# Two 64-slot tiles in one pass of the first expert layer, later weight loads, time steps on GpSimd, another load order and more dummy matmuls

## The chip, the cores and the metric

The kernel runs on one core of one Trainium2 chip. The metric is the device time of one execution in microseconds (us); lower is better. The engines are named as the profile names them: PE (TensorE), DVE (VectorE), ACT (ScalarE), POOL (GpSimd) and SP (SyncE, which only issues transfers here).

## The reference

16 images of 3x96x96 pixels are cut into 576 patches of 768 values, and go through five residual steps of width 192:

```
h = tok(x)                          # rms norm, 768 -> 192, rms norm
h = h + ssm(layernorm(h))           # in-projection, conv of 4, dt = softplus(...), scan over time, gate, out-projection
h = h + moe0(layernorm(h))          # softmax router over 8 experts, the best one of each token
h = h + attention(layernorm(h))     # 12 heads of 16, 36 tokens an image
h = h + moe1(layernorm(h))          # shared expert + the best two of 8
# moe0, one token x of expert e:
#   (silu(x @ w1[e]) * (x @ w2[e])) @ w3[e], as bfloat16, times its largest probability; hidden size 512
# moe1: hidden size 768, gate and up limited to 10
```

How many tokens an expert of moe0 gets is only known at run time; the sum over the experts is 576.

## The kernel before

Every engine has a program of its own, written out by hand; semaphores with fixed counts (`wait_ge`) join them, and nothing is scheduled by a tool. All 576 tokens stay in SBUF.

**Start.** SP loads the weights and the patches in two layouts, `xT` (for the matmul, in two halves of the contraction) and `xtok` (for the sums of squares on ACT, in two halves of the tokens), in the order xT 0, xtok 0, xT 1, xtok 1. PE multiplies; DVE and ACT normalise by halves of 288 tokens; PE transposes (line 430) and runs the in-projection (`in_project`, line 417, the line of the helper that makes every matmul).

**Scan.** 24 units (`UNITS`) of two scans each. Per scan PE spreads the B rows into PSUM (`spread_b`), DVE multiplies them in place (`drive`, L1380) and scans (L1392); ACT makes the decay factors (L967); POOL multiplies the result by the C rows (L1214), and PE sums that over the states three units later. The time step dt of channel block c is made from softplus: DVE limits the argument (`low_steps`), ACT takes exp and ln (`ln_exp`) and copies the unlimited argument out (`keep_raw`), DVE takes the larger of the two (`steps_of`, L1362) and multiplies by x (L1365). Blocks 1 and 2, 576 columns each, are done by DVE between scans 4 and 5 and between scans 7 and 8.

**Expert layers.** `split` on POOL turns each expert's f32 weights into bfloat16 parts (L1161 for what is loaded whole, L1169 and L1170 for what passes through the two buffers `land`). `route` and `rank` on PE, then DVE's `slots`, give every token a row of the array `sorted`, in which each expert's tokens begin at a multiple of 128 rows; POOL scatters the rows there (`sort`, L1184). With 576 tokens and 8 experts that is at most 12 tiles of 128 rows. `tile_experts` writes each tile's expert number to `tei`; PE reads them into registers (L675) and addresses the weights by them. ACT loads two tiles ahead (L1003). A tile is two chunks of 256 hidden values. For a chunk PE runs 5 matmuls of 512 columns (`gate_up`), 4 transposes of the chunk two earlier (`turn_h`, L652) and 6 matmuls of 192 columns for the chunk three earlier (`down`); once a tile it transposes the next tile's rows (`turn_x`, L619). ACT (silu, L1049) and DVE (L1499, L1502, L1504) work between. Weighted rows go back by token with a scatter (`place`, L1197), then `back` is read and DVE adds it to h (L1601).

**Second layer's weights.** While the 12 tiles of moe0 run, SP issues the whole-loaded parts of six experts of moe1, one after each tile's transposes, and then `clear(1)`, the copy of blank rows into the second `sorted`. POOL splits seven of these experts during attention, then sorts for moe1, then splits two more.

**Dummy matmuls.** `warm(bank, n)` issues n products of the identity with itself, each two records in the profile.

## Time and profile before

| | us |
|---|---|
| median of 3 runs (523.65 to 527.52) | 523.73 |
| the profiled execution | 526.83 |
| its span, first to last instruction | 525.0 |
| PE busy, share of the span | 402.1, 77% |
| DVE busy | 379.4, 72% |
| POOL busy | 250.2, 48% |
| ACT busy | 217.5, 41% |

Start times in the profile count from the span's start. In brackets behind a row stands how long its engine was idle before it and what ended that. A run of like instructions is one row with its count. Line numbers are those of the kernel before.

### The profile page before, as it was taken

What the parts mean: (1) busy time and instruction counts of PE and PEld (TensorE: products, weight loads), DVE (VectorE), ACT (ScalarE), POOL (GpSimd) and SP (SyncE); (2) the same over time, 40 slices, a digit from 0 to 9 for tenths busy, and PEclk for the clock granted to TensorE, in tenths of its full rate; (3) what the DMA queues carried; (4) which work ended last, traced back from release to release, by engine and by line L of the source; (5) the groups of instructions that cost most, each with busy time, mean ns of one, the idle gap of its engine ahead of it and who ended that gap; (6) DMA issues with size and microseconds to landing.
All of it is one profiled execution on the core that took longest, in us unless ns stands there. A gap on an engine that the chain in (4) does not pass through costs nothing. (4 is left out here: it accounts for less than half of the span.)

```text
span 525.0 us, 8291 instructions
## 1 busy us (share of the span) xinstructions
PE 402.1 (77%) x2553; PEld 267.9 (51%) x2554; DVE 379.4 (72%) x856; ACT 217.5 (41%) x500; POOL 250.2 (48%) x183
## 2 busy tenths in 40 slices
PE   3779557867787752797692998887899999999880
PEld 3757334544464540354462863346756656666540
DVE  1365989999999760554382537998799999989882
ACT  2676745436531020344263451241345554555430
POOL 0039565999997003021024699996077811121110
PEclk9979777899899955898798899998899999999995
DMA  8956603021000002789313432260492331111003
GB/s 281 267 231 209 241 1 110 21 91 41 24 18 0 0 1 76 240 323 356 111 35 89 105 108 64 62 202 25 121 356 64 96 88 36 35 35 37 25 22 110
DMA packets 25777, 57.18 MB, mean 109 GB/s; under 512 B 4608, under 2 KB 14368, under 8 KB 25376
## 3 DMA queue, kind: packets, MB, share of 16 engines
q1 hardware_dynamic: 15152, 43.84, 25.2%
q10 hardware_dynamic: 8288, 8.12, 5.7%
q0 software_dynamic: 2304, 4.80, 2.8%
q8 instruction: 19, 0.31, 0.2%
q14 instruction: 14, 0.11, 0.1%
HBM read 50.10 MB, written 10.42 MB: 115 GB/s over the span
## 5 line engine op out<-in xcount | busy, mean ns | idle before, releaser
L417 PE MATMUL ps<-big 128*128 (+9 forms) x1409 | 268.8, 335 | 61.2 <-DVE big L1392 22.2
L417 PEld LDWEIGHTS ps<-big 128*128 128x128 bf16 (+4 forms) x1409 | 147.2, 117 | 144.2 <-issue 52.2
L1197 POOL DMA_INDIRECT by_token<-big,tag_to x28 | 27.9, 995 | 146.5 <-DVE big L1467 78.0
L1161 POOL TENSOR_TENSOR big<-big 128x1536 bf16<-128x1536 f32 (+3 forms) x34 | 71.7, 2110 | 17.4 <-DVE xn L1272 15.6
L1214 POOL TENSOR_TENSOR big<-big 128x1152 f32<-128x1152 f32 x23 | 60.8, 2642 | 21.0 <-DVE big L1392 15.2
L1392 DVE TENSOR_TENSOR_SCAN big<-big,ps 128x576 f32<-128x576 f32 x48 | 64.9, 1353 | 4.7 <-ACT big L967 0.6
L417 PE MATMUL ps<-big,ident 128*128 128x288 f32 x192 | 62.2, 454 | 1.2 <-DVE big L1426 1.2
L967 ACT ACTIVATE big<-big,negA 128x280 f32<-128x280 f32 x96 | 42.3, 518 | 32.9 <-DVE big L1392 31.0
L1018 ACT ACTIVATE big<-ps 128x512 bf16<-128x512 bf16 x87 | 51.8, 595 | 4.7 <-PE ps L652 4.7
L1049 ACT ACTIVATE ps<-ps 128x256 f32<-128x256 f32 x63 | 23.2, 368 | 65.1 <-PE ps L417 60.3
L1170 POOL TENSOR_TENSOR big<-land 64x768 bf16<-64x768 f32 (+1 forms) x34 | 43.0, 1266 | 2.8
L1502 DVE CAST big<-ps 128x256 bf16<-128x256 f32 x87 | 36.9, 424 | 8.4 <-PE ps L652 4.4
L417 PEld LDWEIGHTS ps<-big,ident 128*128 128x128 f32 x192 | 36.6, 209 | 8.8 <-DVE big L1426 1.6
L1184 POOL DMA_INDIRECT sorted<-big,slot x18 | 16.8, 931 | 47.3 <-DVE slot L1560 42.4
L1504 DVE TENSOR_TENSOR big<-ps,big 128x256 bf16<-128x256 f32 x87 | 36.9, 424 | 3.0
L1380 DVE TENSOR_TENSOR ps<-ps,big 128x576 f32<-128x576 f32 x48 | 35.8, 745 | 2.0 <-PE ps L417 1.8
L652 PE MATMUL ps<-identb,big 128*128 128x128 bf16 x348 | 34.6, 223 | 0.6 <-DVE big L1504 0.6
L652 PEld LDWEIGHTS ps<-identb,big 128*128 128x128 bf16 x348 | 25.7, 100 | 15.3 <-DVE big L1504 2.6
L619 PE MATMUL ps<-identb,big 128*128 128x128 bf16 x132 | 13.7, 230 | 25.7 <-DMA big<-sorted 25.7
L417 PE MATMUL ps<-xnT,big 96*128 96x288 f32 x96 | 26.6, 440 | 4.0 <-ACT xnT L879 4.0
L1007 ACT ACTIVATE big<-ps 128x512 bf16<-128x512 bf16 x33 | 19.6, 593 | 23.2 <-PE ps L619 23.1
L1496 DVE SCALAR_TENSOR_TENSOR ps<-ps,big 128x256 f32<-128x256 f32 x63 | 27.2, 432 | 2.2
(159 smaller groups left out, 433.3 us busy)
## 6 DMA issues: line engine op xcount, KB each, us to landing
big<-in_ex SPq DMA_DIRECT2D x9, 768.0 KB, 4.7
land<-in_ex SPq DMA_DIRECT2D x18, 384.0 KB, 3.1
big<-in_ex SPq DMA_DIRECT2D x9, 576.0 KB, 6.4
big<-in_ex SPq DMA_DIRECT2D x8, 512.0 KB, 4.7
land<-in_ex SPq DMA_DIRECT2D x16, 256.0 KB, 2.7
big<-sorted ACTq DMA_DIRECT2D x31, 129.0 KB, 2.1
big<-in_ex SPq DMA_DIRECT2D x8, 384.0 KB, 5.3
sorted<-in_blank SPq DMA_DIRECT2D x1, 2709.0 KB, 13.8
```

The lines of the kernel that those rows point to most:

```text
L417: return nc.tensor.matmul(o_, l, r, start=start, stop=stop)
L652: last = nc.tensor.transpose(b[:, k, :], t.hb[:, r, k // 2, (k % 2) * P:(k % 2 + 1) * P], identb[:, :])
L967: last = nc.scalar.activation(dA[:, u % DECAY, j, :].rearrange("p (b t) -> p b t", b=HB)[:, :, 1:S], half(dtb[:, c, :], hf).rearrange("p ( ...
L1018: nc.scalar.activation(t.hT[:, r].rearrange("p k m -> p (k m)"), ps[:, 2 + r, 0:CHUNK].bitcast(BF16), ACT.Copy).then_inc(sem(f"hT_done{L}" ...
L1161: link(PV.tensor_tensor(wpair[L][:, e, lo:hi, 0], wf32[L][:, e, lo:hi], wpair[L][:, e, lo:hi, 1], ALU.subtract))
L1170: PV.tensor_tensor(wflat[L][64:128, e, at:at + lay.b], f[64:128], high[64:128], ALU.subtract).then_inc(sem("land_used"), 1)
L1197: PV.indirect_dma_start(out=by_token[L], out_offset=bass.IndirectOffsetOnAxis(ap=tag_to[:, par:par + 1], axis=0), in_=tl[L].ot[:, par, :], ...
L1214: PV.tensor_tensor(w, w, Cb[:, q * QUAD:(q + 1) * QUAD, :], ALU.mult).then_inc(sem("prod_done"), 1)
L1380: V.tensor_tensor(dbx.rearrange("p (j t) -> p j t", j=2), dbx.rearrange("p (j t) -> p j t", j=2), x2, ALU.mult).then_inc(sem("dbx_done"), 1)
L1392: V.tensor_tensor_scan(work[:, u % WORK, j:j + 2].rearrange("p q t -> p (q t)"), dA[:, u % DECAY, j:j + 2].rearrange("p q t -> p (q t)"), ...
L1502: V.tensor_copy(t.hb[:, r, 0, :], up_ps).then_inc(sem(f"h_high{L}"), 1)
L1504: V.tensor_tensor(t.hb[:, r, 1, :], up_ps, t.hb[:, r, 0, :], ALU.subtract).then_inc(sem(f"h_split{L}"), 1)
```

## The change

1. Layer moe0 packs 64-slot half tiles in pairs. Tile n's slots 64 to 127 hold the first 64 tokens of expert n; its slots 0 to 63 hold a half tile of whatever tokens are over 64 in some expert, with that expert in the register. There are always 8 tiles. Each matmul with weights becomes two, for 64 slots each, into the same PSUM bank and other partitions. ACT loads a tile with two transfers of 64 rows. DVE has four small operations more in `slots`.
2. SP waits for the attention weights and for moe0's output before it loads any of moe1's whole parts; loads alternate with the pieces through `land`, and `clear(1)` stands among them.
3. dt of blocks 1 and 2: POOL adds ACT's excess, relu(argument - 30), to the softplus and multiplies by x. DVE loses both `steps_of` calls. The wait of DVE's `drive` on `dtx_made` is new.
4. `xtok` is loaded ahead of the second half of `xT`.
5. Dummy matmuls: 10 before the first transposes, 8 after them, 10 after the out-projection, 20 before moe0's first tile. PE's wait for the split weights moves from every tile to one place.

```diff
-        self.routed = (top * T + E * (SLOTS - 1)) // SLOTS
+        self.routed = max(E, top * T // HALF - 1) if paired else (top * T + E * (SLOTS - 1)) // SLOTS
...
-LAYERS = (Layer(512, 1, 0), Layer(768, 2, 1))
+LAYERS = (Layer(512, 1, 0, True), Layer(768, 2, 1, False))
...
-            for n in range(2):
+            def load_columns(n):
                 k = slice(n * (PK // 2), (n + 1) * (PK // 2))
                 sp.dma_start(xT[:, k, :], a["xT"][:, k, :]).then_inc(sem(f"ld_xT{n}"), 16)
+
+            load_columns(0)
+            for n in range(2):
                 m = slice(n * (NT // 2), (n + 1) * (NT // 2))
                 sp.dma_start(xtok[:, m, :], a["xtok"][:, m, :]).then_inc(sem(f"ld_xtok{n}"), 16)
+            load_columns(1)
...
-            for e in range(early):
-                sp.wait_ge(sem("tx_mm0"), e + 2)
-                load_whole(1, e)
-            clear(1)
+            sp.wait_ge(sem("ld_attn"), 112)
+            for n in range(2):
+                sp.wait_ge(sem(f"back0_{n}"), 16)
+            load_whole(1, 0)
             for e in range(early):
                 load_landing(1, e)
+                if e + 1 < early:
+                    load_whole(1, e + 1)
+                if e == 1:
+                    clear(1)
...
             pe.wait_ge(sem("ld_ident"), 16)
+            warm(7, 10)
...
                 if hf == 0:
+                    warm(7, 8)
                     pe.wait_ge(sem("ld_win"), 16)
...
             out_project(1, range(DC))
+            warm(3, 10)
...
+                def mm_slots(o_, x, e, n, weights, start, stop):
+                    if not lay.paired:
+                        return mm(o_, x, weights(e), start, stop)
+                    mm(o_[0:HALF], x[:, 0:HALF], weights(e), start, stop)
+                    return mm(o_[HALF:SLOTS], x[:, HALF:SLOTS], weights(n), start, stop)
...
                     for n in range(lay.tiles):
                         expert(n)
+                    warm(0, 20)
+                    pe.wait_ge(sem("land_used"), 2 * E)
...
-                    pe.wait_ge(sem("land_used"), 2 * e + 2 * (1 + L * E))
+                    if not lay.paired:
+                        pe.wait_ge(sem("land_used"), 2 * e + 2 * (1 + L * E))
...
+                    if lay.paired:
+                        for at, row in ((0, n * HALF), (HALF, (lay.tiles + n) * HALF)):
+                            act.dma_start(t.xt[at:at + HALF, par, :].bitcast(F32), xs_d[L][row:row + HALF]).then_inc(
+                                sem(f"ld_xt{L}_{par}"), 16)
+                        return
...
+            def steps_of(c):
+                pool.wait_ge(sem("dt_ln"), c + 2)
+                pool.wait_ge(sem("dt_over"), c)
+                dt = dt_part(c + 1)
+                PV.tensor_tensor(dt, dt, dtx[:, c, :], ALU.add).then_inc(sem("dt_pool"), 1)
+                pool.wait_ge(sem("dt_pool"), c)
+                PV.tensor_tensor(dtx[:, c, :], dt, xc[:, c, :], ALU.mult).then_inc(sem("dtx_made"), 1)
+
             for u in range(UNITS - 1):
                 hf, c, q = u // per_half, u // NQ % DC, u % NQ
+                if u == 0:
+                    steps_of(1)
+                if u == 3:
+                    steps_of(2)
...
-                if v == 4:
-                    steps_of(2)
                 if v == 5:
                     low_steps(3)
-                if v == 7:
-                    steps_of(3)
...
+                if lay.paired:
+                    link(V.tensor_tensor(move[:], first, start, ALU.add))
+                    link(V.tensor_scalar(move[:], move[:], -float(HALF), float((lay.tiles + E + 1) * HALF), ALU.mult,
+                                         ALU.add))
+                    link(V.scalar_tensor_tensor(rt[:, 1], rank_ps, float(HALF), bcast_e(move[:]), ALU.is_lt, ALU.mult))
+                    link(V.tensor_tensor(rt[:, 0], rt[:, 0], rt[:, 1], ALU.add))
```

PE in moe0, one chunk in the middle of the layer (`ISA` rows set addresses from the expert registers; L417 and L433 are the same helper, L652 and L682 the transposes of `turn_h`). Before:

```order
L417 ISA [waits h_split0]
L417 MATMUL ps<-big 128x512 x2
L417 ISA
L417 MATMUL ps<-big 128x512
L417 ISA
L417 MATMUL ps<-big 128x512 x2
L652 MATMUL ps<-identb,big 128x128 [waits h_split0]
L652 MATMUL ps<-identb,big 128x128 x3
```

After the change:

```order
L433 ISA [waits h_split0]
L433 MATMUL ps<-big 64x512 x4
L433 ISA
L433 MATMUL ps<-big 64x512 x2
L433 ISA
L433 MATMUL ps<-big 64x512 x4
L682 MATMUL ps<-identb,big 128x128 [waits h_split0]
L682 MATMUL ps<-identb,big 128x128 x3
```

The 5 matmuls of 128 slots are 10 of 64 slots, with as many address steps; the transposes stay whole, so that the output shape changes from 64 to 128 rows and back within each chunk.

SP behind the last pieces of moe0's weights. Before:

```order
L362 DMA land<-in_ex 128x512 [waits land_used] x4
L353 DMA big<-in_ex 128x1536 [waits tx_mm0]
L354 DMA big<-in_ex 128x1152
L353 DMA big<-in_ex 128x1536 [waits tx_mm0]
L354 DMA big<-in_ex 128x1152
```

After the change:

```order
L374 DMA land<-in_ex 128x512 [waits land_used] x4
L365 DMA big<-in_ex 128x1536 [waits back0_1,back0_0,ld_attn]
L366 DMA big<-in_ex 128x1152
L374 DMA land<-in_ex 128x768 [waits land_used] x2
L365 DMA big<-in_ex 128x1536
L366 DMA big<-in_ex 128x1152
L374 DMA land<-in_ex 128x768 [waits land_used] x2
L365 DMA big<-in_ex 128x1536
L366 DMA big<-in_ex 128x1152
L380 DMA sorted<-in_blank 48x14448
```

All of these transfers now stand behind the end of moe0, and each whole part behind the pieces of the expert before it.

POOL at the start of the scan (L1214 and L1265 are the product with the C rows, L1161 and L1199 a whole part of `split`). Before:

```order
L1214 TENSOR_TENSOR big<-big 128x1152 [waits cb_ready,scan_done,land_used]
L1161 TENSOR_TENSOR big<-big 128x1024 [waits ld_ex3]
L1214 TENSOR_TENSOR big<-big 128x1152 [waits cb_ready,scan_done,pool_chain]
L1161 TENSOR_TENSOR big<-big 128x768 [waits ld_ex3]
L1214 TENSOR_TENSOR big<-big 128x1152 [waits cb_ready,scan_done,pool_chain]
```

After the change:

```order
L1251 TENSOR_TENSOR big<-big 128x576 [waits dt_over,dt_ln,land_used]
L1253 TENSOR_TENSOR big<-big 128x576 [waits dt_pool]
L1265 TENSOR_TENSOR big<-big 128x1152 [waits cb_ready,scan_done]
L1199 TENSOR_TENSOR big<-big 128x1024 [waits ld_ex3]
L1265 TENSOR_TENSOR big<-big 128x1152 [waits cb_ready,scan_done,pool_chain]
```

Two operations of 576 columns stand ahead of the first product, and two more ahead of the fourth.

## Rows read from the trace of the kernel before

**Rows 1.** Busy time by stage, span, granted clock, DMA share and GB/s

```profile
51.00:174.00 123.00, 89.84 (x404) 58.59 (x402) 115.87 (x123) 57.27 (x136) 98.44 (x58) 0.89 0.18 63
206.00:281.00 75.00, 57.88 (x408) 34.79 (x408) 37.49 (x120) 31.56 (x71) 10.09 (x11) 0.87 0.54 191
```

**Rows 2.** The chain of waits where it leaves moe0: start, us, what

```profile
287.72 6.71 PE ps L417 x32
```

**Rows 3.** Timeline of moe0's tiles: start, us, engine, line, instruction

```profile
207.92 2.31 PE L417 MATMUL ps<-big 128*128 x5 [0.90 <-ACT big L1007]
...
254.43 0.61 PE L619 MATMUL ps<-identb,big 128*128 128x128 bf16 x4 [6.11 <-DMA big<-sorted]
...
265.31 1.79 PE L417 MATMUL ps<-big 128*128 x11
...
273.21 1.79 PE L417 MATMUL ps<-big 128*128 x11
...
280.04 0.69 PE L417 MATMUL ps<-big 128*128 x6 [0.77 <-ACT big L1018]
```

**Rows 4.** Busy time of two stretches inside moe0, columns as in rows 1

```profile
238.00:254.00 16.00, 9.97 (x68) 5.97 (x68) 5.80 (x19) 4.90 (x11) 1.92 (x2) 0.86 0.90 334
254.00:270.00 16.00, 15.54 (x116) 10.29 (x117) 9.57 (x31) 8.55 (x20) 2.87 (x3) 0.82 0.14 40
```

**Rows 5.** Timeline of SP: the first and the last bulk transfer inside moe0

```profile
210.69 0.33 SPq L353 DMA_DIRECT2D big<-in_ex  x1
...
239.53 0.52 SPq L368 DMA_DIRECT2D sorted<-in_blank  x1
```

**Rows 6.** Timeline of attention: matmuls of 32 output rows, and whole-array transposes

```profile
337.31 0.39 PE L796 MATMUL ps<-big 108*32 108x108 f32 x8
...
294.26 1.16 PE L430 MATMUL ps<-ident,xn 96*96 96x96 f32 x12
```

**Rows 7.** What stands between routing and moe0's first tile, on DVE and PE

```profile
193.73 0.20 DVE L1556 SCALAR_TENSOR_TENSOR rt<-tef,ps 96x48 f32<-96x48 f32 x1
...
L675 PEldq TENSOR_LOAD <-tei x20: 295/302/535, 196.0 to 500.6; - x20
...
206.41 0.61 PE L619 MATMUL ps<-identb,big 128*128 128x128 bf16 x4 [13.74 <-DMA big<-sorted]
```

**Rows 8.** Timeline of the first scans: DVE's time steps, PE, POOL

```profile
63.16 7.77 PE L417 MATMUL ps<-big 96*128 96x288 bf16 x27 [2.32 <-ACT big L986]
...
69.09 1.33 DVE L1362 TENSOR_TENSOR big<-big 128x576 f32<-128x576 f32 x1
...
70.46 1.91 DVE L1365 TENSOR_TENSOR big<-big 128x576 f32<-128x576 f32 x1
...
81.42 0.73 DVE L1362 TENSOR_TENSOR big<-big 128x576 f32<-128x576 f32 x1
...
81.64 3.01 POOL L1214 TENSOR_TENSOR big<-big 128x1152 f32<-128x1152 f32 x1 [2.56 <-DVE big L1392]
...
82.19 3.07 DVE L1365 TENSOR_TENSOR big<-big 128x576 f32<-128x576 f32 x1
```

**Rows 9.** Timeline of the start, and the clock there (last row: PE busy, clock, DMA, GB/s)

```profile
17.23 0.84 ACT L859 ACTIVATE big<-big 96x768 f32<-96x768 f32 x1 [2.39 <-DMA big<-in_xtok]
...
29.18 5.71 PE L417 MATMUL ps<-xnT,big 96*128 96x288 f32 x12 [2.53 <-ACT xnT L879]
...
36.49 9.02 PE L417 MATMUL ps<-xnT,big 96*128 96x288 f32 x36 [1.11 <-ACT xnT L879]
...
27.60:34.30 6.70, 5.12 (x11) 0.50 0.96 369
```

**Rows 10.** Timeline of PE in the router of moe0

```profile
185.39 3.93 PE L417 MATMUL ps<-wr,xnT 96*96 96x8 f32 x24
```

**Rows 11.** Timeline of POOL: first split for moe1, and its sort

```profile
292.85 4.93 POOL L1161 TENSOR_TENSOR big<-big 128x1536 bf16<-128x1536 f32 x2 [4.99 <-DVE xn L1272]
...
381.58 0.97 POOL L1184 DMA_INDIRECT sorted<-big,slot  x1 [18.44 <-DVE slot L1560]
```

More of the change, by code:

```diff
@@ L46 @@
 SLOTS = P
+HALF = SLOTS // 2
 CHUNK = 256
@@ L178, in build @@
         bdt = sb("bdt", [P, DC])
+        over = sb("over", [P, DC])
         negA = sb("negA", [P, DC, NS])
@@ L313, in sweep @@
                 step(n, n % 2)
-            rounds = (lay.tiles - start - 3) // 2
-            with eng.Fori(0, rounds) as i:
-                for t in range(2):
-                    step(2 * i + (start + t), (start + t) % 2)
+            rounds = max(lay.tiles - start - 3, 0) // 2
+            if rounds:
+                with eng.Fori(0, rounds) as i:
+                    for t in range(2):
+                        step(2 * i + (start + t), (start + t) % 2)
             for n in range(start + 2 * rounds, lay.tiles):
@@ L610, in turn_x @@
                 def turn_x(n, par):
-                    if L == 1 and isinstance(n, int) and n in (lay.first, lay.first + 1):
+                    if lay.paired:
+                        pe.wait_ge(sem(f"ld_xt{L}_{par}"), 32 * (n // 2 + 1))
+                    elif L == 1 and isinstance(n, int) and n in (lay.first, lay.first + 1):
                         pe.wait_ge(sem("ld_sorted"), 32)
@@ L662, in down @@
                         for k, (hk, part) in enumerate(((0, 1), (2, 1), (0, 0))):
-                            last = mm(ps[:, 4 + par, 0:D], t.hT[:, r, hk + kk, :],
-                                      w("pair", e, at + (2 * c + kk) * D, D, part),
-                                      c == 0 and kk == 0 and k == 0, c == CH - 1 and kk == 1 and k == 2)
+                            last = mm_slots(ps[:, 4 + par, 0:D], t.hT[:, r, hk + kk, :], e, n,
+                                            lambda i, part=part: w("pair", i, at + (2 * c + kk) * D, D, part),
+                                            c == 0 and kk == 0 and k == 0, c == CH - 1 and kk == 1 and k == 2)
                     if c == CH - 1:
@@ L954, in keep_raw @@
                 nc.scalar.activation(dtx[:, c, :].rearrange("p (n t) -> p n t", n=2), ps[:, 8 - 2 * c:10 - 2 * c, 0:TH],
-                                     ACT.Identity, bias=bdt[:, c:c + 1]).then_inc(sem("dt_raw"), 1)
+                                     ACT.Relu, bias=over[:, c:c + 1]).then_inc(sem("dt_over"), 1)
             ln_exp(0)
@@ L1331, in _ @@
                 convolve(n)
+            link(V.tensor_scalar(over[:], bdt[:], -EXP_SAFE, None, ALU.add))
             def split_bc(hf):
@@ L1379, in drive @@
                 dve.wait_ge(sem("b_mm"), v + 1)
+                if hf == 0 and c and v % (2 * NQ) == 0:
+                    dve.wait_ge(sem("dtx_made"), c)
                 V.tensor_tensor(dbx.rearrange("p (j t) -> p j t", j=2), dbx.rearrange("p (j t) -> p j t", j=2), x2,
@@ L1580, in _ @@
             logits = ps[0:TP, 7, 0:NT * E].rearrange("p (n e) -> p n e", n=NT)
+            dve.wait_ge(sem("ld_wr"), 80)
+            link(V.tensor_scalar(steps_half[:], numbers[:, 1:1 + E], float(HALF), None, ALU.mult))
             norm(1, add_state_space)
```

55 lines of the change are left out of this document (28 added, 27 removed).

## The prediction

> **What bounds the kernel now.** I read the busy times by stage first. The scan, 51 to 174 us, is DVE's: 115.9 of 123 us busy. The first expert layer, 206 to 281 us, is nobody's: PE is busy 57.9 of 75 us, DVE and ACT less than half [rows 1]. The chain of waits leads out of that layer straight into the dummy matmuls and layer norm that follow [rows 2], so a microsecond saved there is one saved at the end. Its timeline shows why it is slow. Between the first matmuls at 265.31 and the like ones at 273.21 lie two tiles, four chunks: 1.98 us a chunk. But from the first gate-up at 207.92 to the last one, 0.52 us (six matmuls of down) behind 273.21, lie 23 chunks in 65.8 us, 2.86 us each; one wait for a tile's rows alone is 6.11 us [rows 3]. The two stretches beside each other say what does it: with the DMA engines 0.90 busy PE runs 68 matmuls in 16 us, with them at 0.14 it runs 116 [rows 4]. The bulk traffic is the second layer's weights and the blank rows, issued by SP from 210.69 to 239.53 [rows 5].
>
> **The change part by part**, against the profiled execution's own 526.83 us (span 525.0), which is 3.1 us over the median of the runs.
>
> *Paired tiles and later loads.* 24 chunks become 16 and the bulk transfers leave the stage. What is one chunk worth now? Before, in the undisturbed stretch, 1.98 us. Now it has 10 + 12 matmuls of 64 slots instead of 5 + 6 of 128. Whether two of them run side by side no row shows for 64 columns of the array. The nearest is attention, where eight records for 32 output rows each, with moving data of their own, start and end in 0.39 us [rows 6]. A lone one cannot take less than the transposes do, twelve in 1.16 us, some 0.083 us from start to start for 96 columns [rows 6]; eight in a row would be 0.66 us and the last one's tail. So they overlap, and I take pairs to overlap too. Bounds for a chunk: below, nothing lost, 1.98 us; above, no overlap: the eleven matmuls' 1.79 us [rows 3] double, 3.8. I take 2.3, close to the lower end because that row is the nearest: 0.3 us for eleven more matmuls to issue and for the change between 64 and 128 rows four times a chunk.
>
> The Trainium skill bears on just this place, in TensorEngine Tiling (Array Packing), Tiling Modes: changing the tiling mode, as against the tile within a mode, drains TensorE. By that rule the cost is the first rival's, and the sum 7.2 us higher; no row here shows such a drain separately.
>
> The stage's start moves. DVE's four operations at 0.20 us, 0.24 with the wait between [rows 7], put off the sort by 0.95 us. PE reads registers, about 0.65 us each (302 ns load, the rest address work), 12 before and 8 now; both end before the rows come at 206.41. The 20 dummies follow: 40 records at 0.21 us, the rate of those at 287.72 [rows 2], while the clock is at its lower level (1.2 GHz), and half of that once it rises. From about 202 us I get 209.3, which is later than the rows (206.41 + 0.95). First gate-up then 1.3 us behind, at 210.6 instead of 207.92: +2.7. Fifteen steps of 2.3 are 34.5 instead of 65.8: -31.3. The tail, from the last gate-up at 273.73 to 280.73, has three downs: +0.5. Together **-28.1**. ACT's second transfer a tile costs its queue some 0.4 us and goes beside PE, which sets the chunk; two loads are ahead. Without the traffic its 2 us landing is covered by a whole tile.
>
> *Time steps on POOL.* DVE loses 1.33 + 1.91 + 0.73 + 3.07 = 7.04 us [rows 8]. Not all of it comes back. The next drive needs B rows that PE spreads near the end of the block from 63.16 to 70.93 [rows 8], at about 70.0, so of the first pair, which began at 69.09, 0.9 us turns into a wait. After the second pair I allow 0.6 us for the same. **-5.5**; bounds 0 and -7.0. POOL pays 4 x 1.3 us (half of a 1152-column product, 2.64 us in the mean here, 3.01 in the row). I estimate that it falls some 2.5 us behind for a while, since product and split piece nearly fill the time of a unit. PE sums three units later, so about 6 us of lag are hidden. If DVE had to wait for `dtx_made`, scans would queue behind it; it is made before the first product, and wanted only where the first pair of time steps stood, at 69.09.
>
> *Start.* The second `xtok` lands where the second `xT` did, so ACT need not wait the 2.39 us at 17.23 [rows 9]; the squares end before PE's first product, and the first normalisation comes 1.6 us earlier. PE's second half needs the later `xT` only when its first half is through; I allow 0.4. The twelve records at 29.18 take 5.71 us with the clock at 0.50, the 36 at 36.49 take 0.25 us each at full clock [rows 9]: with the gaps filled by dummies, -2.7, if they hold the clock. Part of both is lost where the dummies outlast the wait that they fill; I allow 0.4, two of their records: -1.6 - 2.7 + 0.4 + 0.4. **-3.5**; bounds -1.0 (clock falls all the same) and -4.3.
>
> *Router.* The 24 records of 0.163 us run at the lower clock [rows 10]; at the full one about 0.10: -1.5, transposes -1.0, dummies in the way +0.65, and DVE still has its rows to copy: **-1.4**, bounds +0.7 and -1.9.
>
> *Later loads, behind.* POOL began its splits at 292.85, when the layer norm was done, and was idle 18.44 us before its sort [rows 11]. Now the first whole part is only issued when the attention weights have landed (I estimate 293.5) and needs about 5 us: +5.7. The blank rows get in the way of one pair of pieces, perhaps 5 more. 10.7 of 18.4 are used: nothing on the path, but POOL now works on beside DVE's routing for the second layer, where two-input operations have been seen to take 1.91 and 3.07 instead of about 1 us [rows 8]. **+1.0**, bounds 0 and +2.
>
> Sum: -28.1 - 5.5 - 3.5 - 1.4 + 1.0 = -37.5. That is 489.3 for an execution like the profiled one and **486 us** for the median.
>
> **The rivals.**
> 1. *Drain at every change of shape.* Eleven matmuls take 1.79 us and the six of down alone 0.69 [rows 3], so five of 512 columns take 1.10, 0.22 each, and one of 192 columns at the same rate 0.083. Five of those and the last one's whole run make the 0.69, so a whole run is 0.28; drained, the next waits the difference, 0.195. Four times a chunk is 0.78 instead of my 0.3: 15 x 0.48 = 7.2, so 493. For it: in attention no address step or whole-array product is seen inside such a group. Against: only that 0.39 us for eight leaves little room. 0.17. It is the rule cited above.
> 2. *Pairs do not overlap.* 3.8 us a chunk: 15 x 1.5 and 1 for the tail, 23.5 more: 510. Against it stand rows 6, for it that they are 32 and not 64 columns wide. 0.10.
> 3. *POOL comes too late for the second sort.* If each of seven splits waits 3 us for its load, because a whole part now stands behind the pieces before it, 21 + 10.7 - 18.4 = 13: 499. Against: a split takes 9.9 us, its loads about 7. 0.08.
> 4. *The stage's waits were not the weights'.* If the scatter and the tags hold it at the old mean of 2.86 us a chunk, 15 x 0.56 = 8.4: 494. Against: rows 4. 0.07.
> 5. *Slower.* Each half matmul runs to its end before the next starts, because both write one PSUM bank: with the runs of rival 1, 10 x (0.22 + 0.195) + 12 x 0.28 + 0.3 = 7.8 us a chunk, 15 x 5.5 + 3 = 86 more than forecast: 572. It decides from 4.8 us a chunk on (37.5 / 15 over 2.3). Against: in attention four such outputs share a bank too. 0.03.
>
> **How the numbers follow.** My forecast has 0.55. Its own terms give 478 (chunk 2.0: -4.5; scan and start at their ends: -2.3; router -0.5) to 493 (scan -3, start -1, late +1). The range reaches up over rivals 1, 3 and 4 to 502 and down to 476; rivals 2 and 5, 0.13, and some tails are left out. All cases but one are faster. This kernel's measurement can tell about 1% from no change. Only rival 5, and something like it that I have not thought of, gives a slower one: 0.04; within 1%: 0.03; faster by more: 0.93.
>
> **What would show it.** In the changed profile: pairs of matmuls starting within a few hundredths of each other, and 2.3 us from gate-up to gate-up, 16 chunks; DMA share under 0.2 in the stage; no wait over 1 us for `sorted`; DVE going from scan 4 to drive 5 in about 1 us; the first in-projection records 0.25 us apart; POOL still idle, some 8 us, before its second sort. I am wrong if the chunk is over 3 us, if DVE waits on POOL in the scan, or if the second sort waits for a split.

## The result, and the profile after

The changed kernel takes 494.84 us (median of 4 executions, 492.53 to 495.65) against 524.61 us for the kernel before in the same runs. The ratio is 0.9417, with a 95% interval of 0.9364 to 0.9469. The forecast was 486 us with a range of 476 to 502. The profiled execution took 492.53 us, its span is 490.6 us. For an execution like the profiled one the sum had given 489.3. One execution of a run below (`pool_waits`, 501.42 us) lay 1.8% above that run's fastest and is left out of its ratio.

The first rows are two windows of the changed kernel: the middle of the first expert layer, and the stretch from the end of attention to the second sort (columns as in [rows 1]).

```profile
206.80:232.70 25.90, 25.12 (x306) 14.49 (x306) 17.31 (x57) 13.68 (x33) 4.80 (x5) 1.00 0.13 38
314.00:347.00 33.00, 24.13 (x148) 21.08 (x150) 28.87 (x80) 7.09 (x15) 17.21 (x12) 0.74 0.40 121
```

In the layer PE is now busy 25.12 of 25.90 us, where it was 57.88 of 75 [rows 1], and the DMA share is 0.13 instead of 0.54. In the second window DVE is busy 28.87 of 33 us: that is where part of the gain went.

The timeline of PE in the first expert layer of the changed kernel (start, us, engine, line, instruction, count):

```profile
198.18 0.38 PE L640 MATMUL ps<-identb,big 128*128 128x128 bf16 x4 [1.08 <-DMA big<-sorted]
199.36 1.30 PE L433 MATMUL ps<-big 128*64 x10 [0.79 <-ACT big L1045]
...
206.84 1.95 PE L433 MATMUL ps<-big 128*64 x22 [0.70 <-ACT big L1056]
...
226.18 1.91 PE L433 MATMUL ps<-big 128*64 x22 [0.27 <-ACT big L1056]
...
230.66 1.82 PE L433 MATMUL ps<-big 128*64 x22
232.41 0.40 PE L682 MATMUL ps<-identb,big 128*128 128x128 bf16 x4
232.74 1.82 PE L433 MATMUL ps<-big 128*64 x22
...
247.30 6.07 PE L433 MATMUL ps<-ident 128*128 128x128 f32 x32 [7.02 <-DVE h L1657]
```

Twenty-two matmuls of 64 slots take 1.82 us, where eleven of 128 took 1.79 [rows 3]: the pairs run side by side. From the first gate-up at 199.36 to the last one, 0.54 us (twelve matmuls of down) behind 232.74, are 33.9 us; before it was 65.8. No wait for a tile's rows is left behind the first one. What remains are waits for ACT's copy (L1056): 0.15 to 0.33 us in every other chunk in the middle, and 0.70 ahead of them.

Then the same place in both kernels, DVE's layer norm ahead of the second expert layer. The kernel before:

```profile
364.55 1.79 DVE L1272 TENSOR_SCALAR xn<-h,mv,rstd 96x192 f32<-96x192 f32 x6
366.38 0.76 DVE L1440 CAST big<-xn 96x1152 bf16<-96x1152 f32 x1
```

and the changed one, DVE, POOL and PE:

```profile
322.07 8.62 DVE L1323 TENSOR_SCALAR xn<-h,mv,rstd 96x192 f32<-96x192 f32 x6
330.73 2.02 DVE L1482 CAST big<-xn 96x1152 bf16<-96x1152 f32 x1
...
322.15 5.05 POOL L1199 TENSOR_TENSOR big<-big 128x1536 bf16<-128x1536 f32 x2
327.30 0.82 POOL L1207 TENSOR_SCALAR big<-land 64x768 bf16<-64x768 bf16 x1
328.20 1.46 POOL L1208 TENSOR_TENSOR big<-land 64x768 bf16<-64x768 f32 x1
...
325.19 0.56 PE L446 MATMUL ps<-ident,xn 96*96 96x96 f32 x2 [2.35 <-DVE xn L1323]
327.38 0.55 PE L446 MATMUL ps<-ident,xn 96*96 96x96 f32 x2 [1.63 <-DVE xn L1323]
...
347.23 0.97 POOL L1222 DMA_INDIRECT sorted<-big,slot  x1 [15.10 <-DVE slot L1613]
```

The six operations are the same and take 8.62 us instead of 1.79, and the copy takes 2.02 instead of 0.76; PE waits for them. POOL runs its seventh split meanwhile. The first of the six began 0.08 us before POOL's split operation and took 0.34 us. Each of the other five ended about 0.1 us after one of POOL's, and they took 0.99 to 2.80 us (325.19 and 327.38 are transposes behind two of them). The wait doesn't show as a wait. It stands inside the duration of the DVE operation.

The stages of the profiled executions, in us, read from the first and last scan, the first scatter of each sort, the first gate-up and the dummies behind the layer:

| stretch | before | changed | difference | forecast |
|---|---|---|---|---|
| start to the first scan | 53.7 | 50.6 | -3.2 | -3.5 |
| first scan to last scan | 118.9 | 111.8 | -7.2 | -5.5 |
| last scan to the first sort | 22.9 | 22.5 | -0.4 | -1.4, +0.95 for DVE's four operations |
| first sort to the first gate-up | 12.3 | 14.5 | +2.1 | +1.75 |
| first gate-up to the dummies behind the layer | 79.8 | 47.9 | -31.9 | -30.8 |
| from there to the second sort | 93.9 | 99.9 | +6.1 | +1.0 |
| second sort to the end | 143.4 | 143.4 | 0 | 0 |

### The profile page after: what moved, and what is told of

Same layout as the page of the kernel before. It is cut to its first block, busy times and chain, and to the rows that moved or that the text cites. A ratio compares the mean times of both kernels' runs of the same rounds, so it can differ in the third digit from the quotient of the medians.

```text
span 490.6 us, 8319 instructions
## 1 busy us (share of the span) xinstructions
PE 382.6 (78%) x2669; PEld 259.7 (53%) x2690; DVE 368.9 (75%) x818; ACT 206.3 (42%) x476; POOL 250.6 (51%) x183
## 4 chain that ended last, share of the span: by engine, by line
DVE 26%; PE 15%; issue 6%; DMA 2%; ACT 1%; DVEq 0%; SPq 0%; ACTq 0%; POOL 0%; POOLq 0%
PE ps L433 14%; DVE big L1544 4%; DVE ps L1538 4%; DVE big L1534 3%; DVE big L1698 2%; DVE big L1546 2%; DVE xn L1323 2%; DVE big L1691 1%; DMA big<-by_token 1%; DMA by_token<-big,tag_to 1%; PE ps L682 1%; DVE big L1509 1%; DVE tags L1525 1%; DVE big L1679 0%; DVE big L1482 0%
## 5 line engine op out<-in xcount | busy, mean ns | idle before, releaser
L433 PE MATMUL ps<-big 128*128 (+11 forms) x1477 | 241.7, 323 | 62.7 <-DVE big L1438 23.0
L433 PEld LDWEIGHTS ps<-big 128*128 128x128 bf16 (+4 forms) x1497 | 135.2, 115 | 137.4 <-issue 44.9
L1235 POOL DMA_INDIRECT by_token<-big,tag_to x24 | 24.0, 1001 | 120.7 <-DVE big L1509 78.1
L1199 POOL TENSOR_TENSOR big<-big 128x1536 bf16<-128x1536 f32 (+3 forms) x34 | 71.3, 2097 | 22.4 <-DMA big<-in_ex 13.2
L1265 POOL TENSOR_TENSOR big<-big 128x1152 f32<-128x1152 f32 x23 | 60.3, 2622 | 1.8 <-DVE big L1438 0.4
L433 PE MATMUL ps<-big,ident 128*128 128x288 f32 x192 | 57.6, 428 | 1.2 <-DVE big L1468 1.2
L1000 ACT ACTIVATE big<-big,negA 128x280 f32<-128x280 f32 x96 | 42.3, 518 | 29.5 <-DVE big L1438 27.6
L1056 ACT ACTIVATE big<-ps 128x512 bf16<-128x512 bf16 x79 | 47.1, 596 | 5.5 <-PE ps L682 5.4
L433 PE MATMUL ps<-ident 128*128 128x128 f32 x172 | 27.0, 330 | 16.9 <-issue 9.8
L433 PEld LDWEIGHTS ps<-big,ident 128*128 128x128 f32 x192 | 33.8, 193 | 7.7 <-DVE big L1468 1.6
L433 PEld LDWEIGHTS ps<-ident 128*128 128x128 f32 x172 | 26.3, 244 | 17.2 <-issue 9.9
L682 PE MATMUL ps<-identb,big 128*128 128x128 bf16 x316 | 30.7, 220 | 1.2 <-DVE big L1546 1.1
L682 PEld LDWEIGHTS ps<-identb,big 128*128 128x128 bf16 x316 | 21.7, 97 | 16.1 <-DVE big L1546 5.4
L1534 DVE TENSOR_SCALAR big<-ps 128x256 f32<-128x256 f32 x63 | 26.2, 416 | 1.9 <-ACT ps L1087 1.7
```

What stands on the lines that cost most here:

```text
L433: return nc.tensor.matmul(o_, l, r, start=start, stop=stop)
L682: last = nc.tensor.transpose(b[:, k, :], t.hb[:, r, k // 2, (k % 2) * P:(k % 2 + 1) * P], identb[:, :])
L1000: last = nc.scalar.activation(dA[:, u % DECAY, j, :].rearrange("p (b t) -> p b t", b=HB)[:, :, 1:S], half(dtb[:, c, :], hf).rearrange("p ( ...
L1056: nc.scalar.activation(t.hT[:, r].rearrange("p k m -> p (k m)"), ps[:, 2 + r, 0:CHUNK].bitcast(BF16), ACT.Copy).then_inc(sem(f"hT_done{L}" ...
L1199: link(PV.tensor_tensor(wpair[L][:, e, lo:hi, 0], wf32[L][:, e, lo:hi], wpair[L][:, e, lo:hi, 1], ALU.subtract))
L1265: PV.tensor_tensor(w, w, Cb[:, q * QUAD:(q + 1) * QUAD, :], ALU.mult).then_inc(sem("prod_done"), 1)
```

## The experiments

**One part at a time: pairs and loads.** First the changed kernel with the old order of loads.

```diff
-            sp.wait_ge(sem("ld_attn"), 112)
-            for n in range(2):
-                sp.wait_ge(sem(f"back0_{n}"), 16)
-            load_whole(1, 0)
+            for e in range(early):
+                sp.wait_ge(sem("tx_mm0"), e + 2)
+                load_whole(1, e)
+            clear(1)
             for e in range(early):
                 load_landing(1, e)
-                if e + 1 < early:
-                    load_whole(1, e + 1)
-                if e == 1:
-                    clear(1)
```

> The changed kernel with the second layer's whole parts and blank rows loaded during the first expert layer again, as before. Theory A (the bulk traffic held the rows that a tile waits for): waits for a tile's rows of several us come back, a chunk is about 2.9 us in the mean instead of 2.23, the layer is 8 to 15 us longer; but POOL starts its splits 5.7 us earlier after it and most of the disturbed layer norm goes, 3 to 6 us. In sum 497 to 505 us. Rival B (pairing alone cured it, the traffic costs nothing beside 16 chunks): the layer stays at 33 us, and with POOL earlier the time is 489 to 492 us.

It took 502.32 us (ratio 0.9554, 0.9476 to 0.9633). PE's timeline in the layer has the waits again:

```profile
211.29 0.40 PE L636 MATMUL ps<-identb,big 128*128 128x128 bf16 x4 [1.72 <-DMA big<-sorted]
...
222.03 0.40 PE L636 MATMUL ps<-identb,big 128*128 128x128 bf16 x4 [1.59 <-DMA big<-sorted]
...
233.14 0.40 PE L636 MATMUL ps<-identb,big 128*128 128x128 bf16 x4 [1.87 <-DMA big<-sorted]
...
244.40 1.17 PE L429 MATMUL ps<-big 128*64 x12 [4.40 <-ACT big L1052]
```

The layer, to the dummies behind it, is 59.4 us instead of 47.9, 11.4 longer, as theory A had it. Only 4.3 of that come before the last gate-up, from the waits for rows. The other 7.1 are in the tail: there PE waits 4.40 us for ACT, ACT for DVE, and DVE for the scatter of a finished tile (`place`):

```profile
242.93 0.15 DVE L1514 COPY tag_w<-tags 128x1 f32<-128x1 f32 x1 [5.62 <-DMA by_token<-big,tag_to]
```

Behind that wait the granted clock is 0.50, and twelve matmuls of down take 1.17 us instead of 0.71. The layer norm, with POOL earlier, was 1.8 us, as expected; but attention's products, treated below, were disturbed more (9.3 us in sum against 6.8), the way from the layer to the norm was 82.7 us instead of 74.8, and the stretch behind the layer didn't become shorter: 100.6 us.

Then the kernel before with the new order of loads alone, the same diff the other way round.

> The kernel before, with only the order of SP's loads changed as in the change (no pairs). Theory A: the layer's 24 chunks run at 2.0 to 2.1 us, 23 steps in 48 us instead of 65.8, so 17 us fewer there; behind it the same disturbed layer norm, 5 to 6 us more: 511 to 514 us. Rival B (the stalls come from the scatter and the tags, not from the traffic): steps stay at 2.8 us and the time is 524 to 531 us.

It took 518.82 us (0.9874, 0.9801 to 0.9947), slower than expected. The layer behaved as in theory A: 64.0 us instead of 79.8, 15.8 fewer. Of that, 6.8 were lost between the layer and the second sort (100.6 instead of 93.9), one more than allowed. Another 1.5 us were lost at the start, where nothing was changed, and the expectation had been made from the median of the kernel before, 3.1 us under the profiled execution that it took its stretches from. Together the two runs split the layer's gain: pairs alone bring 20.4 us, late loads alone 15.8, both 31.9. They overlap by 4.3. Up to the last gate-up pairs save 27.6 and late loads 15.7, both together 31.9, as the same waits can't be saved twice. The tail goes the other way: pairs with early loads lose 7.1 us there.

**The time steps.** The changed kernel with the two operations per block on DVE again.

```diff
             for u in range(UNITS - 1):
-                if u == 0:
-                    steps_of(1)
-                if u == 3:
-                    steps_of(2)
...
+                if v == 4:
+                    steps_late(1)
                 if v == 5:
                     low_steps(3)
+                if v == 7:
+                    steps_late(2)
```

> The changed kernel with the addition and the product for the time steps of blocks 1 and 2 on DVE again, at the places where they stood before. Theory A (DVE paces the scan, so what it loses it gains): the scan is 5 to 7.5 us longer, 500 to 502.5 us. Rival B (part of the gain in the scan came from elsewhere, as from the clock that the earlier dummies hold): 2 to 4 us longer, 497 to 499 us.

It took 500.94 us (0.9559, 0.9488 to 0.9631). The scan is 118.6 us long, as in the kernel before, against 111.8. DVE's timeline:

```profile
65.57 1.33 DVE L1411 TENSOR_TENSOR big<-big 128x576 f32<-128x576 f32 x1
66.94 1.91 DVE L1413 TENSOR_TENSOR big<-big 128x576 f32<-128x576 f32 x1
...
77.78 0.73 DVE L1411 TENSOR_TENSOR big<-big 128x576 f32<-128x576 f32 x1
78.55 3.08 DVE L1413 TENSOR_TENSOR big<-big 128x576 f32<-128x576 f32 x1
```

These are the durations of [rows 8] to 0.01 us. An operation of this shape takes 0.73 us when nothing is in its way; so the other 4.1 of the 7.05 us are waits. That they are for POOL follows from [rows 8]: the product that starts at 82.19 ends 0.6 us behind POOL's operation from 81.64 to 84.65.

**What disturbs the layer norm.** First the seventh split was held back until the norm and its copies are done.

```diff
             for e in range(early, SPLIT_ATTN):
+                if e == SPLIT_ATTN - 1:
+                    pool.wait_ge(sem("rows"), 2)
                 split(1, e)
```

> POOL's seventh split for the second layer waits until DVE has made the copies that follow the layer norm. Theory A (each normalising operation of DVE waits for the POOL operation that runs beside it): the six TENSOR_SCALARs from xn take about 1.8 us together instead of 8.6, the CAST 0.8 instead of 2.0, the second sort starts about 7 us earlier and still finds POOL free; the time is 6 to 7.5 us under the changed kernel's, 487 to 489 us. Rival B (the layer norm is slow for another reason, as the queue of PE or the later loads themselves): the operations keep their 8.6 us, and the sort then comes later because the last split ends later; 495 to 500 us.

Three executions took 492.57 to 495.98 us, in the middle 494.42 (0.9423, 0.9332 to 0.9515): no gain, though A's mechanism is in the trace. DVE's timeline:

```profile
324.68 1.79 DVE L1325 TENSOR_SCALAR xn<-h,mv,rstd 96x192 f32<-96x192 f32 x6
326.51 0.76 DVE L1484 CAST big<-xn 96x1152 bf16<-96x1152 f32 x1
...
331.11 0.92 DVE L1724 TENSOR_SCALAR rt<-rt 96x48 f32<-96x48 f32 x1
332.35 1.88 DVE L1726 TENSOR_SCALAR rt<-rt 96x48 f32<-96x48 f32 x1 [0.31 <-ACT rt L1172]
...
336.84 0.87 DVE L1733 TENSOR_TENSOR rt<-rt 96x48 f32<-96x48 f32 x1
```

The norm has its 1.79 us back, and the split now runs beside the routing, whose operations of 48 columns take up to 1.88 us instead of 0.2. I had overlooked that they wait in the same way. So the split was moved behind the sort:

```diff
-SPLIT_ATTN = 7
+SPLIT_ATTN = 6
```

> Six splits for the second layer stand ahead of its sort and three behind it, instead of seven and two. POOL is then through before DVE's layer norm and routing. Theory A (each DVE operation that needs what POOL uses waits for POOL's running one, wherever it stands): layer norm 1.8 us and the routing's small operations at 0.20 us each, 6 to 7 us fewer from the out-projection to the second sort than in the changed kernel; 487 to 489.5 us. Rival B (the split comes too late for the tiles of its expert, or the scatters of finished tiles stand behind it): a wait of PE for the split weights or of ACT for the scatter inside the second layer, which takes 2 to 7 us longer; 491 to 496 us.

It took 489.57 us (0.9322, 0.9284 to 0.936), as in theory A. The norm (six operations in 1.79 us) and the routing are both undisturbed, the stretch to the second sort is 94.7 us instead of 99.9, 5.2 fewer where 6 to 7 were expected. The stretch behind it is 1.3 us longer (144.7), so a little of B is there too. DVE's and POOL's timelines:

```profile
324.43 1.79 DVE L1323 TENSOR_SCALAR xn<-h,mv,rstd 96x192 f32<-96x192 f32 x6
...
342.44 0.97 POOL L1222 DMA_INDIRECT sorted<-big,slot  x1 [19.69 <-DVE slot L1613]
```

**Which operations wait.** The normalising operation was given a second input from SBUF.

```diff
-                V.tensor_scalar(xn[:, i, :], h[:, i, :], mv[:, i, 0:1], rstd[:, i:i + 1], ALU.subtract,
-                                ALU.mult).then_inc(sem("ln_xn"), 1)
+                V.scalar_tensor_tensor(xn[:, i, :], h[:, i, :], mv[:, i, 0:1], rstd[:, i:i + 1].to_broadcast([TP, D]),
+                                       ALU.subtract, ALU.mult).then_inc(sem("ln_xn"), 1)
```

> The changed kernel with DVE's normalising operation written with two inputs that lie in SBUF (SCALAR_TENSOR_TENSOR, rstd read with a stride of zero) instead of one. Undisturbed it takes about 0.30 to 0.35 us (rows of that shape in the profile). Theory A (an operation with two inputs in SBUF waits for POOL's running one just as the one-input operation in its fast form does): in the norm ahead of the second expert layer the six take 8 to 9 us as they do now, and the time stays, 491 to 496 us. Rival B (only the fast one-input form waits): they take 2.1 us and the time falls by 6 us.

One execution, 499.16 us. In this one the whole of attention came later against POOL, so that only the first of the six met a POOL operation, the last one of the seventh split (the view of one tile: count, shortest, median and longest in ns):

```profile
L1323 DVE SCALAR_TENSOR_TENSOR xn<-h,mv,rstd x6: 402/403/1464, 333.9 to 336.6; 96x192 f32<-96x192 f32 x6
```

That one took 1.464 us, the other five 0.40. It speaks for A, but on one operation; the time decides nothing here. Of the 6.6 us that the profiled execution is longer, 3.2 stand at the start and in the scan (there DVE waited longer for PE), and 3.2 between the layer and the second sort. There 9.0 us were lost ahead of the norm and 5.8 won back in and behind it. What was slow ahead of the norm is the product by which attention divides its outputs (L1701, two inputs in SBUF). Its view by line in this run, and then in the changed kernel:

```profile
L1701 DVE TENSOR_TENSOR big<-big x6: 1121/2314/3090, 294.9 to 329.3; 128x324 f32<-128x324 f32 x5, 128x108 f32<-128x108 f32 x1
```

```profile
L1701 DVE TENSOR_TENSOR big<-big x6: 495/1051/1816, 291.5 to 316.2; 128x324 f32<-128x324 f32 x5, 128x108 f32<-128x108 f32 x1
```

The six sum to 13.4 and to 6.8 us. In this run and in the one without dummies (13.2 us), the stretch from the layer to the norm is 83.8 and 83.9 us; in the changed kernel it is 74.8. The longer stretch goes with POOL's operations falling on these products. PE waits behind them for DVE, first in this run and then at the same place in the changed kernel:

```profile
298.64 0.95 PE L433 MATMUL ps<-big 128*108 128x432 f32 x2 [2.85 <-DVE big L1679]
```

```profile
292.64 0.95 PE L433 MATMUL ps<-big 128*108 128x432 f32 x2 [0.27 <-DVE big L1679]
```

The products alone don't explain the 9 us, though. PE's own busy time in the stretch is 3.5 us longer as well (70.0 against 66.5), at a granted clock of 0.93 instead of 0.97. In the next run one input of the products stays in PSUM.

```diff
-                V.reciprocal(rden[:, :, 0:G], ps[:, 7, 0:HA * GT].rearrange("p (a t) -> p a t", a=HA)[:, :, 0:G]
-                             ).then_inc(sem("sums_read"), 1)
+                inverse = ps[:, 7, 0:HA * GT].rearrange("p (a t) -> p a t", a=HA)[:, :, 0:G]
+                V.reciprocal(inverse, inverse).then_inc(sem("sums_read"), 1)
                 dve.wait_ge(sem("sums_read"), g + 1)
-                V.tensor_tensor(yT[:, :, g * GT:g * GT + G], yu[:, g % 2, :, 0:G], rden[:, :, 0:G],
+                V.tensor_tensor(yT[:, :, g * GT:g * GT + G], yu[:, g % 2, :, 0:G], inverse,
```

> The changed kernel with the reciprocals of attention left in PSUM, so that DVE's product has one input in SBUF and one in PSUM. Theory A (only an operation with two inputs in SBUF, or a one-input one in its fast form, waits for POOL): the six products take 3 us in sum instead of 6.8 (or 13), attention is 2 to 4 us shorter; the layer norm behind it stays disturbed at 7 to 9 us. 490 to 493 us, with less spread between executions. Rival B (the products are covered by PE's other work): 494 to 496 us.

493.98 us (0.9394, 0.9356 to 0.9432), no gain over the changed kernel and at the edge of rival B's range. The operations did what A says:

```profile
L1701 DVE TENSOR_TENSOR big<-big,ps x6: 267/492/493, 294.0 to 318.1; 128x324 f32<-128x324 f32 x5, 128x108 f32<-128x108 f32 x1
```

None waits for POOL any more, 2.73 us in sum. But the stretch from the layer to the norm was 75.7 us, no shorter than in the changed kernel: where the disturbance is the small one, it is covered, as B says. Whether the same edit helps where the products sum to 13 us, no run tells. The norm behind it still took 7.7 us.

> Both cures together: six splits ahead of the second sort, and the product of attention from PSUM. Theory A (they remove the same kind of wait at two places, and add): 2 to 4 us under the 489.6 us of the six splits alone, 485.5 to 488 us. Rival B (attention's waits were hidden, or PSUM as an output slows the reciprocal): 489 to 491 us.

Both together took 486.5 us (median of 6, 485.58 to 491.47; ratio 0.9279, 0.9237 to 0.932), the fastest kernel of this study. It beats both kernels; whether it beats the six splits alone (0.9322) the overlapping intervals leave open. The number is theory A's, the mechanism isn't shown: of the 2.5 us between the two profiled executions, only 0.6 lie between the first layer and the norm, where attention is, 1.0 behind that, and 1.3 in the first layer, which neither edit touches.

**How much executions differ.** The changed kernel once more, without an edit.

> The changed kernel once more, to see what part of it differs between executions. Theory A (the product of attention on DVE, 0.5 to 0.6 us where it meets no POOL operation, waits up to 3 us where it does, and which it meets depends on how POOL's splits fall beside attention): executions lie between 492 and 501 us, and in the profiled one the time from the dummies behind the first expert layer to the second sort is 100 us if the six products sum to about 7 us and 102 to 104 if they sum to about 13. Rival B (only the clock differs): that stretch is 100 us within 1.

493.93 us (0.9406, 0.9366 to 0.9445), with 493.02 to 495.15 in its four executions. The products summed to 7.0 us and the stretch to the second sort was 100.6 us. None of the eight executions of the changed kernel was as long as 497, so the large disturbance of attention, which theory A expected in some of them, didn't come up in the two profiled ones (6.8 and 7.0 us) and doesn't show in the times of the others. What decides whether it comes I didn't find.

**Dummies and load order.** The changed kernel without `warm(7, 10)`, `warm(7, 8)`, `warm(3, 10)` and `warm(0, 20)`:

```diff
-            warm(7, 10)
-                    warm(7, 8)
-            warm(3, 10)
-                    warm(0, 20)
```

> The changed kernel without its four new groups of dummy matmuls. Theory A (they hold TensorE's clock): the first records of the in-projection and the 24 of the router's product run at the lower clock again (0.48 and 0.163 us each), some 2.5 us more at the start and 1.5 at the router; at the first tile of the first expert layer the first gate-ups are at the lower clock for some microseconds, 2 more. 498 to 502 us. Rival B (the clock rises and falls as it did, and the dummies only stand in the way): 493 to 495 us.

499.67 us (0.9502, 0.9459 to 0.9546), theory A. PE's timeline has the in-projection's first records, the router's and the first gate-ups at the lower clock (granted 0.50, 0.53 and 0.50):

```profile
28.87 6.10 PE L433 MATMUL ps<-xnT,big 96*128 96x288 f32 x12 [2.54 <-ACT xnT L908]
...
178.40 3.75 PE L433 MATMUL ps<-wr,xnT 96*96 96x8 f32 x24
...
202.55 2.35 PE L433 MATMUL ps<-big 128*64 x10 [0.79 <-ACT big L1041]
```

With the dummies these were, in the changed kernel:

```profile
27.92 3.13 PE L433 MATMUL ps<-xnT,big 96*128 96x288 f32 x12
...
175.25 2.51 PE L433 MATMUL ps<-wr,xnT 96*96 96x8 f32 x24 [0.22 <-ACT xnT L912]
```

and 1.30 us for the ten gate-ups, at a granted clock of 1.00, 0.83 and 1.00. By stretch the dummies are worth 3.8 us at the start, 1.0 around the router and 2.1 in the layer, and cost 1.2 ahead of its first tile. These are differences of single executions, and the start alone differs by up to 2 us between runs in which it is the same. A part of the run's length beyond that is the disturbed attention.

> The changed kernel with xT 1 loaded ahead of xtok 1 again. Theory A (the prediction's: the first normalisation comes 1.6 us earlier by the new order, less 0.4 for the later xT): 1 to 1.5 us slower than the changed kernel, 496 us, with ACT waiting 2.4 us for xtok 1. Rival B (PE's embedding product, which starts when xT 0 lands and ends at 23.5 us, sets the start, not ACT): no difference, 494 to 495 us.

```diff
-            load_columns(0)
             for n in range(2):
+                load_columns(n)
                 m = slice(n * (NT // 2), (n + 1) * (NT // 2))
                 sp.dma_start(xtok[:, m, :], a["xtok"][:, m, :]).then_inc(sem(f"ld_xtok{n}"), 16)
-            load_columns(1)
```

497.51 us (0.9485, 0.9443 to 0.9527). The first scan starts at 52.3 instead of 50.6, and ACT waits for `xtok` as before:

```profile
17.62 0.84 ACT L891 ACTIVATE big<-big 96x768 f32<-96x768 f32 x1 [2.60 <-DMA big<-in_xtok]
```

So 1.7 us go with the load order, theory A; ACT's wait shows the mechanism, but 1.7 us is within what the start differs by. The further 1.8 us of that run lie behind the first expert layer.

**The order of the pairs.** All five gate-ups of one half first, then the five of the other.

```diff
-                    for k, (xk, part) in enumerate(split):
-                        mm_slots(o_, t.xT[:, par, xk, :], e, n,
-                                 lambda i, part=part: w("pair", i, c * 2 * CHUNK, 2 * CHUNK, part), k == 0, False)
...
+                    for half_no in (range(2) if lay.paired else (None,)):
+                        for k, (xk, part) in enumerate(split):
+                            mm_slots(o_, t.xT[:, par, xk, :], e, n,
+                                     lambda i, part=part: w("pair", i, c * 2 * CHUNK, 2 * CHUNK, part), k == 0, False,
+                                     half_no)
```

> The changed kernel with each chunk's ten gate-up matmuls in another order: the five for slots 0 to 63, then the five for slots 64 to 127, so that only one pair of neighbours uses the two halves of the array. Theory A (a pair overlaps only as neighbours): ten matmuls take about 2.2 us instead of 1.30, a chunk is 0.9 us longer, 16 chunks 14 us: 505 to 510 us. Rival B (the hardware queue lets later ones pass, or the loads of weights and not the rows set the pace): no change.

One execution, 497.9 us. PE's timeline:

```profile
201.12 1.56 PE L433 MATMUL ps<-big 128*64 x10 [0.79 <-ACT big L1051]
...
221.60 2.08 PE L433 MATMUL ps<-big 128*64 x22
```

Neither expectation holds. Ten matmuls take 1.56 us: more than the 1.30 of neighbouring pairs, by about one matmul of 512 columns (0.22), and far less than the 2.2 of no overlap. The layer is 1.8 us longer, not much more than a single wait for ACT adds in another execution (1.65 us in the run with six splits), and in its middle the waits for ACT are gone. Started in program order, 0.22 us apart, the ten would take 2.2 us. So the two halves overlap also where their matmuls are not neighbours: in the trace the first matmul of the second half starts 0.26 us behind the first of all, ahead of the first half's third.

## Why the prediction was right, and where not

The direction, the range and the main mechanism held. The point forecast was 8.8 us too low, from two causes.

The smaller, 3.2 us, is in the sum for the profiled execution: 489.3 against 492.5. It is the balance of these steps:

- **Paired tiles and later loads, -28.1.** Measured by stretch, -31.9 + 2.1, and 0.95 of the DVE operations is counted in the latter: -29.8 against -29.05. The chunk, of which I took 2.3 us, is 2.36 us in the middle (206.84 to 232.74, 11 chunks), and 2.26 over all fifteen steps since the first ones have no down; the 0.5 us for the tail didn't come. The bounds of 1.98 and 3.8 were wide; the row of the eight attention matmuls had pointed to the right end. Rivals 2 and 5 fell to the 1.82 us for 22 matmuls. Rival 4 fell too: the waits for rows went with the loads (15.8 us with the loads alone). The first gate-up comes 0.4 us later behind the sort than I thought, and that it is so close is luck. I had the dummies end last. The rows did: ACT issued its first loads 10.3 us behind the first scatter instead of 8.7, and with two transfers a tile the first transposes came 3.0 us behind that issue instead of 2.1. Before, and changed:

```profile
204.29 0.84 ACTq L1003 DMA_DIRECT2D big<-sorted  x2
```

```profile
190.94 6.16 PE L433 MATMUL ps<-ident 128*128 128x128 f32 x40 [9.84 <-issue]
195.19 2.46 ACTq L1038 DMA_DIRECT2D big<-sorted  x4
```

  The dummies end at 197.10, 1.1 us ahead of the transposes at 198.18. Without dummies the issue came 8.8 us behind the first scatter; why it is later with them stays open.
- **The drain, rival 1.** I counted four changes of shape a chunk. The order has two, as down is followed by the next gate-up of the same shape: the order of instructions ahead of the prediction shows it. Between the groups at 230.66 and 232.74 lie 2.08 us; the like ones of the kernel before are these:

```profile
271.37 1.79 PE L417 MATMUL ps<-big 128*128 x11
272.99 0.39 PE L652 MATMUL ps<-identb,big 128*128 128x128 bf16 x4
273.21 1.79 PE L417 MATMUL ps<-big 128*128 x11
```

  that is 1.84 us. The difference of 0.24, less 0.03 for the group itself, leaves 0.1 us for each of two changes, and each has its share: the transposes start 1.75 us behind the group instead of 1.62, and the next group 0.33 behind the transposes instead of 0.22. By the Trainium skill, TensorEngine Tiling (Array Packing), Tiling Modes, such a change drains TensorE; the rows agree that each change costs something, with a price of half of what the rival took, and half as often. No run separates a drain from other costs of a change.
- **Time steps, -5.5.** Measured -7.2, and 6.8 when undone alone. The step that missed is the allowance of 1.5 us for waits that would take the place of the removed work. Such waits did come, but one that stood in the kernel before, and that I hadn't counted, went. Before, and changed:

```profile
79.28 0.77 DVE L1380 TENSOR_TENSOR ps<-ps,big 128x576 f32<-128x576 f32 x1 [1.82 <-PE ps L417]
```

```profile
66.36 0.77 DVE L1426 TENSOR_TENSOR ps<-ps,big 128x576 f32<-128x576 f32 x1 [0.40 <-PE ps L433]
...
72.36 0.77 DVE L1426 TENSOR_TENSOR ps<-ps,big 128x576 f32<-128x576 f32 x1 [0.94 <-PE ps L433]
...
74.97 0.77 DVE L1426 TENSOR_TENSOR ps<-ps,big 128x576 f32<-128x576 f32 x1 [0.39 <-PE ps L433]
```

  1.73 us of waits for PE against 1.82: the balance is nil, and the whole 7.04 us came back. My lower bound of -7.0 was passed by 0.2.
- **Start, -3.5.** Measured -3.2, but the shares aren't settled: undone alone, the dummies are worth 3.8 us and the load order 1.7, which is more than the 3.2 of both, and runs with the same start have their first scan anywhere from 50.3 to 52.3.
- **Router, -1.4.** Measured, without the 0.95, -1.3.
- **Later loads, behind, +1.0.** This step failed: +6.1. I named the contention of POOL and DVE and took its size from rows 8, but placed it in the routing and gave it bounds of 0 and 2. POOL's seventh split ended 84.8 us behind the dummies instead of 75.4 and so fell on the layer norm, where five of six operations waited for POOL: 6.8 us there and 1.3 for the copy. Attention, 74.8 us from the dummies to the norm instead of 76.8, gave 2.1 of it back, at a granted clock of 0.97 instead of 0.94. The 9.4 us of delay are close to my own number (10.7), and the chain from it to the norm was in [rows 11] and the diff: POOL's idle 18.44 us ahead of its sort contained the norm as well as the routing. I asked whether POOL would be late for its sort, and not what DVE does in the time into which POOL's work moved. Rival 3, POOL too late for that sort, fell: POOL was idle for 15.10 us ahead of it, where I had 8, as DVE was late itself.

The mechanism is shown by its removal: seven splits, held back, move the disturbance to the routing and gain nothing; six splits remove it and gain 5 us. Neither run changes the loads' order, so it isn't the later loads themselves that slow the norm. The Trainium skill, SBUF — State Buffer, SBUF: two separate sides, says that VectorE and GpSimd share one pair of SBUF ports as an exclusive lock for a whole instruction, and that a VectorE operation needs it in a fast two-port form, or with two inputs from SBUF while GpSimd reads SBUF. The runs agree in each case: TENSOR_SCALAR 1.79 to 8.62 us for six, a two-input product 0.49 to 3.09 us, and the same product with one input in PSUM never over 0.493 us. A statistics operation of the norm with one input (L1351, at 321.27) kept its 0.35 us beside a POOL operation that ran from 320.61 to 322.07. What the page says of two such inputs in the norm itself rests here on one operation of 1.464 us.

The larger cause of the 8.8, 5.4 us (0.2 more is rounding), is the way from the profiled execution to the median. The profiled execution before lay 3.1 us over its median, and I carried that over as if the changed kernel's would too. It lay 2.3 us under its own. The executions of one series differ by 3 to 6 us here, and one pair of them carries that into any sum. The ends that I gave for my own terms don't add up either: they are 479 and 492, not 478 and 493.

## What to carry to other kernels

When work on GpSimd is moved in time, list what VectorE does in the stretch that it is moved into, and look for operations with two inputs in SBUF, or with one in the fast form (here TENSOR_SCALAR and CAST from SBUF to SBUF): each can wait for a whole GpSimd instruction, and the wait stands in its duration, not in its idle time. Holding the GpSimd work back by a wait only moved the collision here; put it where VectorE reads PSUM, or give the VectorE operation one input in PSUM. The latter gains time only where the wait isn't covered: in attention it took 4.1 us of waits off VectorE and nothing off the kernel. And a forecast made against one profiled execution should get the spread of executions as a term of its own, in both directions.

## What the hardware showed that I had not expected

- Two series of matmuls for different halves of the array's columns overlap even when the program has five of one and then five of the other: 1.56 us for ten, against 1.30 as neighbours.
- A VectorE operation of 48 columns that takes 0.18 us alone took 1.88 us beside a GpSimd split.
- The waits that loads cause in a layer and the gain from having fewer tiles don't add: 20.4 and 15.8 us alone, 31.9 together. Where the bulk loads lasted as long as the tiles, the tail lost 7.1 us more, behind a wait of 5.62 us for a scatter.
